# A two-layer attention and expert kernel: padded key blocks, score matmuls of a whole bank, value products of four heads in one burst

## What was changed

- **Scores.** `k_st` holds the keys padded with zeros, so that one matmul of 128 rows and 512 columns scores two or four heads. C0 has 6 and C1 has 12 such tasks per block for the maxima, and as many for the exponentials, each with one bf16 mask matmul and one f32r matmul of 512 columns (some of C0's are two of 256). DVE's maximum is a plain reduction of 512 columns per task; ACT's exponential takes 512 columns per task.
- **C2** keeps its strips, but `four_strips` interleaves two maxima and two exponentials on four strips; in slots 0 and 3 a second pair of maxima follows that waits for DVE (`max_done`).
- **Values.** A burst of `values` takes four heads, each in a column strip of its own of 32 columns. ACT copies two bursts at once (128x512), and `comb0` and `comb1` are four transposes each.
- **Maxima.** The matmuls `place0`, `place1` and DVE's additions are gone. SP writes the rows by DMA (`put_maxima`, eight DMAs per block of 2 or 4 rows of 1 KB), and the first exponential of a block waits for them (`max_land`).
- **Modulation.** The vectors of all blocks are computed in the prologue by four matmuls, gated by DVE, stored to `mod_dram`, and read back by SP, one DMA per block (`load_mod`); the gates of each layer come by one DMA (`load_gates`).
- **Order.** A table `WHEN` (in 48ths of a block) replaces `order`. `ahead` and `earlier` carry the steps across from C0 to C1, so C1's first blocks are prepared inside C0's last two. Slots per block are 6, 12 and 8. Three matmul groups `sel` are left per block of C0 and C1, four in C2.
- **Start.** POOL sets the padded keys to zero (at the start, and in the first four blocks of C1); SP issues the later loads after the gates are done.

```diff
+        WHEN = ({"stat": 0, "xhat": 4, "ht": 8, "q": 12, "k": 16, "comb0": 20, "qd": 24, "v": 28, "ot": 30, "rows": 32,
+                 "sel0": 33, "sel1": 36, "sel2": 40, "y": 44},
...
+        PAIR_SLOTS = (range(0, 4), range(4, 6), range(6, 8), range(8, 12), range(12, 14), range(14, 16), range(0), range(0))
...
+            def put_maxima(c, b, r):
+                sp.wait_ge(mt_out, n_of(c, b) + 1)
+                m = c.per_group
+                for part in range(2):
+                    row = c.krows + part
+                    for g in range(GROUPS):
+                        sp.dma_start(q_st[row:P:c.strip, r, g, :].bitcast(F32),
+                                     max_t[32 * part + g * m:32 * part + (g + 1) * m, r % 2, :].bitcast(F32)
+                                     ).then_inc(max_land, 16)
...
+            sp.wait_ge(pro_dve, 12)
+            sp.dma_start(mod_dram.rearrange("l b c -> b l c"), mod_rows.rearrange("p l a d -> p l (a d)")
+                         ).then_inc(mod_store, 16)
             for dst, src in late_loads:
                 sp.dma_start(dst, src).then_inc(loads_late, 16)
...
+            def exp_gate(c, b, t):
+                tn = TASKS_BEFORE[c.index] + b * c.tasks + t
+                if t == 0:
+                    pe.wait_ge(max_land, 128 * (n_of(c, b) + 1))
...
+            def four_strips(maxima, exps):
+                if maxima:
+                    c, b, r1, turns = maxima
+                    max_gate(c, b, turns[-1])
+                if exps:
+                    c, b, r, heads = exps
+                    exp_gate(c, b, heads[0] if heads[0] == 0 else heads[-1])
+                for k in range(BLK):
+                    if maxima:
+                        for s in turns:
+                            g, rows = strip_of(max_task(c, s), c.krows)
+                            last = nc.tensor.matmul(ps_max[:, s % 2, k * S:(k + 1) * S], q_st[rows, r1, g, k * P:(k + 1) * P],
+                                                    k_st[rows, r1, g, :], start=True, stop=True)
...
-            def values(c, b, r, h):
+            def values(c, b, r, q):
+                pe.wait_ge(exp_done, TASKS_BEFORE[c.index] + b * c.tasks + (q + 1) * c.per_quad)
...
                 for kb in range(BLK):
+                    for m in range(4):
+                        if c.index == 2:
+                            slot, at, first, width = m, kb * S, 0, S
+                        elif kb == 0:
+                            slot, at, first, width = m // 2, (m % 2) * S, 0, S
+                        else:
+                            slot, at, first, width = 2, m * P, P, P
+                        kv = (2 * q + m // 2, q, 4 * q + m)[c.index]
+                        last = nc.tensor.matmul(ps_out[32 * m:32 * m + c.hd + 1, (q % 2) * S + first:(q % 2 + 1) * S],
+                                                v_tok[c.index][:, r, kb, kv, :],
+                                                probs[:, 4 * (q % 2) + slot, at:at + width],
+                                                start=(kb == 0), stop=(kb == 1), skip_group_check=True)
```

More of the change, by code:

```diff
@@ new lines, in opening, with opening_max @@
+        def opening(c):
+            table = []
+            bank = 0
+            for b in range(2):
+                for name in PREP[c.index]:
+                    table.append((c, b, b, name, bank))
+                    if name not in NO_PE:
+                        bank = 1 - bank
+            table.append((c, 0, 0, "rows", bank))
+            return table
+        def opening_max(c, at):
+            first = len(PREP[c.index])
+            if not first <= at < 2 * first:
+                return range(0)
+            return range((at - first) * c.tasks // first, (at - first + 1) * c.tasks // first)
@@ L1415, in _ @@
+            act.wait_ge(zero_store, 16 * 8)
+            run(act, CFGS[0], segment)
+            segment(CFGS[1], 0, 0)
+            segment(CFGS[1], 1, 1)
+            with act.Fori(0, (NB - RING) // RING) as g:
+                for k in range(RING):
+                    segment(CFGS[1], g * RING + (2 + k), (2 + k) % RING)
+            load_select(CFGS[2])
+            for b in range(NB - 2, NB):
+                segment(CFGS[1], b, b % RING)
+            finish(CFGS[1])
             act_moe(act)
-            run(act, CFGS[2], start, segment, finish)
+            for entry in opening(CFGS[2]):
+                step(*entry)
@@ new lines, in start @@
+            def start(c):
+                for at, entry in enumerate(opening(c)):
+                    step(*entry)
+                    for s in opening_max(c, at):
+                        row_maxima(c, 0, 0, s)
+            def segment(c, b, r):
+                for i, (before, behind) in enumerate(plan(c, b, r)):
+                    for s in max_turns(c, b, i):
+                        row_maxima(*ahead(c, b, 1), (r + 1) % RING, s)
+                    for entry in before + behind:
+                        step(*entry)
+                    if beside(c, b, i, "softmax"):
@@ L1794, in exp_scores @@
-                nc.tensor.matmul(bank[:, 0:S], k_st[rows, r, g, 0:P], q_st[rows, r, g, :], start=not c.causal,
-                                 stop=True, skip_group_check=True)
-                last = nc.tensor.matmul(bank[:, S:S + w], k_st[rows, r, g, P:S], q_st[rows, r, g, second],
-                                        start=False, stop=True, skip_group_check=True)
-                last.then_inc(exp_mm, 1)
-            def values(c, b, r, h):
-                hn = HEADS_BEFORE[c.index] + b * c.heads + h
-                pe.wait_ge(exp_done, hn + 1)
-                if h % 2 == 0:
-                    at_least(pe, strips_out, PAIRS_BEFORE[c.index] + b * c.pairs + h // 2)
-                if h == 0:
+                    pe.wait_ge(exp_done, tn + 1 - (t + c.tasks - max(k for k in range(c.tasks) if k % 3 == t)))
@@ L1839, in _ @@
[L1839 to L1841 removed]
+                bank = work[bank]
+                pe.wait_ge(max_done, tasks_until(c, b))
+                for k in range(BLK):
+                    last = nc.tensor.transpose(bank[0:c.heads, k * P:(k + 1) * P],
+                                               row_max[:, r2, k, 0:c.heads], ident)
```

1098 lines of the change are left out of this document (582 added, 516 removed), and 2 rows, old and new, of the table WHEN.

## The computation

```python
mod = (silu(c) @ wmod).reshape(16, 6, 1, 128)
ga = (2 * (ga >= 0) - 1) * maximum(abs(ga), 0.25)            # gb likewise
h = layernorm(x) * (1 + ca) + sa
x = x + ga * attention(h)                                    # C0: 8 heads of 16, 4 key heads, rope,
                                                             # causal window of 128 + 4 sinks
h = layernorm(x) * (1 + cb) + sb
x = x + gb * ffn(h)                                          # C1: 16 heads of 8, 4 key heads, causal;
                                                             # then top 2 of 8 experts
# second layer: C2: 16 heads of 8, no mask; then top 1 of 8 experts with a capacity
scores = einsum('bhtd,bhsd->bhts', q, k) * scale
attn = softmax(scores); out = einsum('bhts,bhsd->bhtd', attn, v) @ Wo
```

## Baseline

| what | value |
|---|---|
| median of 3 runs | 2384.65 us (2352.98 to 2395.42) |
| the profiled execution | 2348.22 us, its span 2346.4 us |
| PE busy | 2131.0 us, 91% of the span |
| PE weight loads (PEld) | 1331.8 us, 57% |
| DVE / ACT / POOL busy | 1139.8 / 892.8 / 403.2 us |
| chain that ended last | PE 59%, issue 32%, DVE 4%, POOL 2%, ACT 2% |

### One profiled run, no edit

One profiled execution on the slowest core, in us unless ns is written; L12 is line 12 of the kernel. 1 busy time (PEld: TensorE's weight loads), 2 busy tenths in 40 slices (PEclk: granted clock), 3 DMA queues, 4 the chain that ended last, 5 costly groups with the idle time before them and its releaser, 6 DMA issues.

```text
span 2346.4 us, 35332 instructions
## 1 busy us (share of the span) xinstructions
PE 2131.0 (91%) x11152; PEld 1331.8 (57%) x11152; DVE 1139.8 (49%) x4250; ACT 892.8 (38%) x1820; POOL 403.2 (17%) x643
## 2 busy tenths in 40 slices
PE   5999999789999999999979999779999999999490
PEld 3665666455555565556558888645555555554260
DVE  3544554254443453444348888744544444544102
ACT  2443344324443453434332222224554545454130
POOL 2111111121121121112000000012121212121505
PEclk8998999858787895879689999959998989999595
DMA  6000000000000000000000000100000000000132
GB/s 214 1 1 1 1 0 0 1 1 1 1 1 2 1 2 2 1 1 1 1 1 1 1 0 0 36 1 1 1 1 2 1 2 1 1 1 3 47 108 76
DMA packets 26218, 30.38 MB, mean 13 GB/s; under 512 B 3744, under 2 KB 19392, under 8 KB 25664
## 3 DMA queue, kind: packets, MB, share of 16 engines
q1 hardware_dynamic: 24000, 24.08, 3.2%
q0 software_dynamic: 2048, 4.20, 0.6%
HBM read 19.88 MB, written 8.39 MB: 12 GB/s over the span
## 4 chain that ended last, share of the span: by engine, by line
PE 59%; issue 32%; DVE 4%; POOL 2%; ACT 2%; DMA 1%; SPq 0%; POOLq 0%; DVEq 0%; ACTq 0%
PE ps_out L1812 14%; PE ps_four L1794 6%; PE ps_four L997 5%; PE ps_max L1008 5%; PE ps_max L1759 3%; PE ps_max L1760 2%; PE ps_four L1674 2%; PE ps_four L1787 2%; PE ps_four L1699 2%; PE ps_four L1718 2%; PE ps_work L1699 2%; PE ps_work L1679 2%; PE ps_max L1064 1%; PE ps_four L1055 1%; POOL attn_f L633 1%
## 5 line engine op out<-in xcount | busy, mean ns | idle before, releaser
L1812 PE MATMUL ps_out<-attn_f,v_all 128*9 128x256 f32 (+3 forms) x2560 | 648.0, 381 | 5.8 <-ACT attn_f L1383 5.2
L1394 ACT ACTIVATE attn_f<-ps_four 128x384 f32<-128x384 f32 (+1 forms) x640 | 340.2, 532 | 612.8 <-PE ps_four L1796 604.2
L1812 PEld LDWEIGHTS ps_out<-attn_f,v_all 128*9 128x9 f32 (+1 forms) x2560 | 194.6, 95 | 269.8 <-issue 72.3
L1794 PE MATMUL ps_four<-q_st,k_st 26*128 26x256 f32 (+1 forms) x640 | 260.8, 407 | 0.2 <-DVE q_st L1602 0.2
L1581 DVE CUSTOM_DVE_ANT_0 ps_max<-ps_max,q_masks 128x128 f32<-128x128 f32 (+1 forms) x768 | 256.3, 378 | 0.0
L1588 DVE TENSOR_REDUCE row_max<-ps_max 128x2 f32<-128x512 f32 x256 | 170.1, 686 | 137.0 <-PE ps_max L1764 136.9
L1383 ACT COPY attn_f<-ps_out 9x512 f32<-9x512 f32 (+1 forms) x320 | 183.5, 574 | 128.9 <-PE ps_out L1812 127.7
L1794 PEld LDWEIGHTS ps_four<-q_st,k_st 26*128 26x128 f32 (+1 forms) x640 | 126.4, 197 | 74.8 <-issue 24.0
L1796 PE MATMUL ps_four<-q_st,k_st 26*128 26x256 f32 (+2 forms) x640 | 164.0, 256 | 0.0
L1008 PEld LDWEIGHTS ps_max<-wd,o_both 128*128 128x128 f32 x1024 | 134.9, 193 | 18.5 <-DVE o_both L904 8.4
L1008 PE MATMUL ps_max<-wd,o_both 128*128 128x128 f32 x1024 | 137.1, 277 | 5.9 <-DVE o_both L904 5.6
(11 more groups left out here) (250 smaller groups left out, 3387.2 us busy)
## 6 DMA issues: line engine op xcount, KB each, us to landing
wd<-in_L_ffn_W SPq DMA_DIRECT2D x16, 256.0 KB, 2.8
gates_all<-in_select SPq DMA_DIRECT2D x3, 1024.0 KB, 7.4
x_all<-in_L_attn_x SPq DMA_DIRECT2D x8, 256.0 KB, 7.0
slots_dram<-attn_f SPq DMA_DIRECT2D x8, 256.0 KB, 5.6
h_tok<-slots_dram SPq DMA_DIRECT2D x8, 256.0 KB, 2.8
y_dram<-o_both SPq DMA_DIRECT2D x8, 256.0 KB, 2.5
out_x<-x_all SPq DMA_DIRECT2D x16, 128.0 KB
wgu<-in_L_ffn_Wg SPq DMA_DIRECT2D x1, 1024.0 KB, 5.7
```

Source lines behind the costliest of these rows:

```text
L1394: nc.scalar.activation(probs[:, h % 4, 0:w], ps_exp[:, h % 3, 0:w], ACT.Exp, scale=c.scale).then_inc(exp_done, 1)
L1794: nc.tensor.matmul(bank[:, 0:S], k_st[rows, r, g, 0:P], q_st[rows, r, g, :], start=not c.causal, stop=True, skip_group_check=True)
L1812: last = nc.tensor.matmul(ps_out[0:c.hd + 1, (h % 2) * S + first:(h % 2 + 1) * S], v_tok[c.index][:, r, kb, kv, :], probs[:, h % 4, kb * S ...
```

## Timing with the edit

New time over old: 0.8036, so faster.

The changed kernel takes 1875.73 us (median of 10 runs, 1868.69 to 1879.19) against 2356.75 for the kernel before, whose ten runs spread from 2320.88 to 2395.42: a ratio of 0.8036, 95% interval 0.7996 to 0.8075. The ratio leaves out the slower executions of the kernel before (it uses the three from 2320.88 to 2352.98 us), so it is not the quotient of the two medians, 0.796. The forecast was 1950, the range 1690 to 2150. The profiled execution took 1877.55 us with a span of 1875.7.

The account below looks back on a forecast made before the run. PE time per block, and waits that let the clock fall, were taken to bound the kernel. Blocks of 1318 us plus 600 for the rest gave span 1918; (1918 + 1.8) × 1.0155 = 1950 us, range 1690 to 2150.

Parts of the forecast that it names:

- What bounds: Whole kernel: PE time per block counts, and the waits that let the clock fall; PE busy 2131.0 of 2346.4 us.
- Values and scores: PE per block, C0, C1, C2: scores become 5.4, 9.2, 5.2 us; values, with column strips overlapping, 1.8, 3.6, 4.8.
- the second rival: Values bursts: column strips overlap by neighbours only, 117 us more, 2069 us; chance 0.19.
- PE's own work: Per block at full clock: 14.6 us in C0, 19.8 in C1, 19.2 in C2.
- The new wait: Every block: PE waits about 2.5 us for the eight DMAs of the maxima, 6.5 us less 4.
- PE meanwhile has ... about 4 us: Every block: exponential tasks, a burst, a routing step and maxima occupy PE about 4 us while the DMAs run.
- The clock: Every block of C0 to C2: 10 us at half clock, 5 us lost.
- A fall in each block: C0 to C2: a 2.5 us wait lowers the clock in every block, at a price between nothing and 8 us.
- the first rival: All blocks: waits come out shorter than 2.5 us and the clock doesn't fall, 240 us less, 1706 us; chance 0.20.
- C2's waits: C2: idle 6.5 us a block, including 2.7 for two second pairs of maxima that wait for reductions.
- The edges: Outside the blocks: C1's opening goes, 52.6 us less; prologue 12 us more; C2's opening and the tail within a few us.
- The factor: Whole time: span plus 1.8 us is multiplied by 1.0155, the earlier median over the profiled execution.

Follow-up runs that it names:

- e1: Changed kernel, but SP brings the row maxima of the block before, with the exponential's scale a thousandth: 1818.10 us.
- e5: Changed kernel, but row maxima are kept in another order of heads, so SP brings them with two DMAs a block instead of eight: 1814.16 us.
- e2: Changed kernel, but all four heads of a values burst write to the first column strip instead of one each: 2070.87 us.
- e10: Changed kernel with two DMAs for the maxima instead of eight and new WHEN tables for C1 and C2: 1737.45 us, ratio 0.7494 to the kernel before.
- e6: Changed kernel, but three more DMAs of a few bytes are issued ahead of the eight in each C0 block: 1913.98 us.
- e7: As e5, but in C2 DVE takes the maxima of half of the keys, 256 columns per reduction instead of 512: 1742.77 us.
- e11: As e10, but C2's double pairs of maxima stand in slots 2 and 4 instead of 0 and 3: 1772.16 us.

## Looking back

### Why the prediction came out as it did

- **What bounds.** Right that PE's time per block had to fall and that waits would take over. In C0 the forecast has no name for what bounds it now: not PE and not the DMA but the loop across four engines (e1, e5).
- **Values and scores.** Right, in C0 and C1 in size too. Column strips overlap as the row strips did; e2 prices it at 195 us. The rule of the Trainium skill ("TensorE: Matmul & The Clock Gate", Part 3 on packing), that matmuls start and end in program order, would have given half the overlap: the second rival, 2069 us. The trace disagrees: passes on one strip follow each other (16 of them take 3.62 us in e2), so the four that start together at 1283.06 lie on four strips and belong to four heads, though in the program each head's two passes stand together. PE's own work in C0 is 14.6 us a block, the figure forecast; in C1, where e10 shows it nearly free of the clock, PE is busy 243.79 / 290 × 24.8 = 20.8 us at a mean clock of 0.97, so some 20 at full clock, against 19.8. In C2 it was mis-sized: 16.4 us in the block shown, against 19.2. No run takes back the padded scores or the steps that were dropped alone, so which of C2's terms was too dear stays open.
- **The new wait.** The step "PE meanwhile has ... about 4 us" was mis-sized. In C0 three groups of `sel` stand behind the transposes as well, so that PE has about 5.4 us and waits 1.2, not 2.5. In C1 the chain is 2 us longer than forecast, since ACT copies the padded keys first; the forecast gave those copies no price at all. In C2 PE waits 3.3 us there.
- **The clock.** "A fall in each block" was right for C1 (mean 0.84 means 2 × 0.16 × 28.5 = 9 us at the low level, against 10). It was wrong for C0, where the wait came out shorter and the clock stays at 0.99: there the first rival holds. e6 shows that a wait of 3 us would have brought the falls, though at 1.4 us each. C2 spends 2 × 0.28 × 35.7 = 20 us of a block at the low level, twice the forecast; as PE is idle in part of it, it costs some 8.5 us (the block shown), not 5.
- **C2's waits.** Forecast 6.5 us a block (its terms, 3.6 and 2.7, add up to 6.3), measured 11.6. Left out were those for the normalised input and the steps that hang on it (L1769, L1774, L1779, L1789), each behind DVE's reductions in DVE's order. e7 shows that these reductions are on the path. So a C2 block of 36.0 us is 16.4 of work, 11.05 of idle time and 8.5 of clock, where the forecast had 19.2, 6.5 and 5: idle time and clock were put too low, by 4.6 and 3.5 us, and the work too high by 2.8, which hides a part of that. Which wait lets C2's clock fall is not shown: e7 shortened waits and the clock rose a little, in e11 it fell though PE was idle for less.
- **The edges.** C1's opening is gone as forecast. The prologue and the opening of C2 were each 10 us too dear: neither the gate chain nor the later loads delayed the first exponential (57.8 us, before 56.4).
- **The factor.** The three runs known at the time had a median of 1.0155 times the profiled execution; over ten it is 2356.75. The changed kernel's profile lies within 2 us of its median. That alone put 30 us into the forecast, of the 74 by which it is too high; nearly all of the rest is the 43 that the stages leave after C0's miss and C2's have cancelled.

### What to carry to other kernels

When a change takes a third off the engine that bounds, write down the next loop across the engines, not only the new wait: a wait that is removed from such a loop comes back at its next step (C0 in e5). Price what the bound engine's new layout asks of the others (here four narrow copies per block on ACT), and what stands ahead of it in their order. Where a chain of small DMAs sets a wait, count issues before bytes: two in place of eight took 62 us off. And count the clock by itself, from the busy time in its low stretches: work that was put back on PE (e2) returned in part through a higher clock.
